# Rescheduling the node steps of a five-stage graph kernel, and moving one-hots from VectorE to ScalarE

### What does this kernel compute?

```python
x = ln(x + relu(segment_sum((x @ W[rel])[src] * norm * sigmoid((x @ wg[rel])[src]), dst)))      # L = 0
x = ln(x + segment_sum((x @ W.T + b)[col], row))                                               # L = 1
ei = concat([x[src], edge_attr])                                                               # L = 2
msg = sigmoid(ei @ Wg + bg) * (maximum(ei @ W1 + b1, 0) @ W2 + b2)
x = ln(x + ln(segment_sum(msg, dst) + x) * gamma + beta)
for layer in (a, b):                                                                           # L = 3, 4
    h = (y + segment_sum(y[col], row) / deg) @ W.T + b
    y = silu(ln(h) * g + beta)
x = ln(x + y)
```

### Which lines change?

- PE's transposes and product of the node step: after tiles 8 and 10 instead of 9 and 12 (L = 0, 1), after tiles 2 and 4 instead of 3 and 6 (L = 3, 4).
- DVE's use of the product: at j = 15 instead of 13 (L = 0, 1), at j = 9 instead of 7 (L = 3, 4), with the pieces behind it shifted by one or two; two of them now both at j = 13.
- L = 2: POOL's second power operation of a node step is done in the next turn, after the gather of j = 5.
- L = 2: the one-hots, made by DVE four tiles at a time with one comparison, are made by ACT two tiles at a time as relu(1 - |lane - local|), two Abs and one Relu.
- The table of blocks per tile gives block 48 instead of 0 for tiles behind the last one; DVE waits on `done` at j = 1 and after the last turn.

```diff
@@ -208,6 +208,7 @@
         acc_clear = sem("acc_clear")
         b2_clear = sem("b2_clear")
         located = sem("located")
+        apart = sem("apart")
         ones_in = sem("ones_in")
         rec_in = [sem(f"rec_in{i}") for i in range(RING)]
         gathered = [sem(f"gathered{i}") for i in range(U)]
@@ -255,6 +256,7 @@
             for k, v in (("at", 1), ("atc", 1), ("gp", 4), ("low", 2), ("core", 2), ("msg", 2), ("gs", U // 2), ("sig", 2)):
                 sp.sem_inc(e[k], v)
             sp.sem_inc(summed[2], 2)
+            sp.sem_inc(hot[2], PAIRS)
 
             for k, a in enumerate((src, dst, edge_type)):
                 load("edges", raw[:, k, :].bitcast(I32), a.rearrange("(p t) -> p t", p=EPP))
@@ -431,7 +433,7 @@
 
                 rw = WORDS[HALF[L]]
 
-                def turn(c):
+                def turn(c, second=False):
                     for j in range(BODY):
                         q_, s, r = j // CH, j % U, rec[:, j * rw:(j + 1) * rw]
                         if j % CH == 0:
@@ -450,15 +452,19 @@
                         pool.indirect_dma_start(out=G[:, s, 0:width], out_offset=None, in_=table,
                                                 in_offset=bass.IndirectOffsetOnAxis(ap=r[:, column:column + 1], axis=0))\
                             .then_inc(gathered[s], 16)
+                        if second and j == 5:
+                            deviation(c - (NODE + 1), 0, "var2", "std2", (c - NODE) * 2 - 1)
 
                 if L == 2:
                     with pool.Fori(0, NODE) as c:
                         turn(c)
-                    with pool.Fori(NODE, TURNS) as c:
-                        turn(c)
+                    turn(NODE)
+                    deviation(0, 0, "var", "std", 0)
+                    with pool.Fori(NODE + 1, TURNS) as c:
+                        turn(c, second=True)
                         deviation(c - NODE, 0, "var", "std", (c - NODE) * 2)
-                        deviation(c - NODE, 0, "var2", "std2", (c - NODE) * 2 + 1)
                     i = TURNS - NODE
+                    deviation(i - 1, 0, "var2", "std2", 2 * i - 1)
                     deviation(i, 0, "var", "std", 2 * i)
                     deviation(LASTB, 1, "var", "std", 2 * i + 1)
                     deviation(i, 0, "var2", "std2", 2 * i + 2)
@@ -624,7 +630,8 @@
                     ch.step(V.scalar_tensor_tensor(out=in_, in0=end[:, u], scalar=tcol[:, j:j + 1], in1=part_,
                                                    op0=ALU.is_gt, op1=ALU.mult))
                     ch.wait()
-                    ch.step(V.tensor_tensor(of_, in_, lane[:, u], ALU.mult))
+                    ch.step(V.scalar_tensor_tensor(out=of_, in0=lane[:, u], scalar=-float(LASTB), in1=in_,
+                                                   op0=ALU.add, op1=ALU.mult))
                     ch.wait()
                     ch.step(V.tensor_reduce(tbf[:, k, j:j + 1], of_, mybir.AxisListType.X, ALU.add))
                     if k == 0:
@@ -633,6 +640,8 @@
                         ch.wait()
                         ch.step(V.tensor_reduce(tbf[:, 2, j:j + 1], part_, mybir.AxisListType.X, ALU.add))
                     ch.wait()
+                ch.step(V.tensor_scalar(tbf[:, k, :], tbf[:, k, :], float(LASTB), None, ALU.add))
+                ch.wait()
                 if k == 0:
                     ch.step(V.tensor_scalar(tbf[:, 3, :], tbf[:, 0, :], float(P), None, ALU.mult))
                     ch.step(V.scalar_tensor_tensor(out=tbf[:, 2, :], in0=tbf[:, 2, :], scalar=float(SLOTS - P),
@@ -790,6 +799,8 @@
                         if j >= LAG:
                             add_tile(L, c * BODY + j - LAG, j - LAG, width, ps[(j - LAG) % 4])
                         if with_node:
+                            if j == 1:
+                                dve.wait_ge(done[L], c * BODY + BODY)
                             node(L, j, c - NODE, 0, None)
 
                 with dve.Fori(0, NODE) as c:
@@ -799,6 +810,7 @@
                     turn(c, True)
                     ch.leave(TURNS - NODE)
                 load_node(HALF[L])
+                dve.wait_ge(done[L], TILES + BODY)
                 for j in range(BODY + LAG):
                     node(L, j, TURNS - NODE, 0, None)
                     node(L, j, LASTB, 1, LASTB)
@@ -866,7 +878,7 @@
                     dve.wait_ge(S["xs"], i + 1)
                     dve.sem_inc(went_on, 1)
                     ch.step(V.tensor_tensor(X_(node_block() if b is None else b), xs[:, par, :], rows["beta"][:, :], ALU.add))
-                if j == 13:
+                if j == 15:
                     dve.wait_ge(S["mm"], i + 2)
                     dve.wait_ge(S["sto"], prev * 16 + 16)
                     V.tensor_tensor(st[:, par, 0:width], ps[4 + par][:, 0:width], bias, ALU.add).then_inc(S["st"], 1)
@@ -883,31 +895,31 @@
                         dve.wait_ge(S["sto"], prev * 16 + 16)
                     V.scalar_tensor_tensor(out=xs[:, par, :], in0=acc_(b), scalar=rdeg[:, bass.ds(b, 1)],
                                            in1=X_(b), op0=ALU.mult, op1=ALU.add).then_inc(S["xs"], 1)
-                if j == 7:
+                if j == 9:
                     dve.wait_ge(S["mm"], i + 2)
                     ch.step(V.tensor_tensor(h, ps[4 + par][:, 0:D], bias, ALU.add))
-                if j == 8:
+                if j == 10:
                     ch.wait()
                     dve.sem_inc(S["st"], 1)
                     statistics(par, h)
-                if j == 9:
+                if j == 11:
                     ch.wait()
                     moments(par, S["var"])
-                if j == 10:
+                if j == 12:
                     ch.step(scaled(par, t, h, g))
-                if j == 11:
+                if j == 13:
                     inverse(par, S["std"], i)
                     ch.wait()
-                if j == 12:
+                if j == 13:
                     shifted(par, t, t, be).then_inc(S["ts"], 1)
-                if j == 14:
+                if j == 15:
                     dve.wait_ge(S["sg"], i + 1)
                     if L == 3:
                         V.tensor_tensor(X_(node_block() if b is None else b), t, sg[:, par, :], ALU.mult).then_inc(S["ys"], 1)
                     else:
                         ch.step(V.tensor_tensor(h, t, sg[:, par, :], ALU.mult))
                 if L == 4:
-                    if j == 15:
+                    if j == 16:
                         dve.wait_ge(x3_in[par], 16 if par else i * 16 + 16)
                         ch.wait()
                         ch.step(V.tensor_tensor(h, h, x3b[:, par, :], ALU.add))
@@ -945,19 +957,16 @@
                     dve.wait_ge(S["std2"], i + 1)
                     normed(par, X_(node_block() if b is None else b), v_).then_inc(S["xs"], 1)
 
-            def hot_quad(c, i):
+            def locate(c, i):
 
                 par, h = i * CH // U, i * CH % U
-                dve.wait_ge(rec_in[i], c * PER[2] + (BEFORE[2] + PER[2]))
                 if h == 0:
+                    dve.wait_ge(rec_in[i], c * PER[2] + (BEFORE[2] + PER[2]))
                     dve.wait_ge(rec_in[i + 1], c * PER[2] + (BEFORE[2] + PER[2]))
+                    dve.wait_ge(hot[2], c * PAIRS + (U // 2 * (par + 1)))
                     dst_of = rec[:, par * U * RW:(par + 1) * U * RW].bitcast(F32).rearrange("p (t w) -> p t w", w=RW)[:, :, 2]
-                    V.tensor_tensor(local[:, par, :], dst_of, node0[:, bass.ds(c * BODY + par * U, U)], ALU.subtract)\
+                    V.tensor_tensor(local[:, par, :], node0[:, bass.ds(c * BODY + par * U, U)], dst_of, ALU.subtract)\
                         .then_inc(located, 1)
-                    dve.wait_ge(located, c * 2 + (par + 1 + TURNS * 2))
-                V.tensor_tensor(onehot[:, h:h + CH, :], lane[:, :].unsqueeze(1).broadcast_to([P, CH, P]),
-                                local[:, par, h:h + CH].unsqueeze(2).broadcast_to([P, CH, P]), ALU.is_equal)\
-                    .then_inc(hot[2], 1)
 
             def attr_low(c, i):
 
@@ -1012,7 +1021,7 @@
                     if node:
                         affine_then_norm(p, c - NODE, 0, None)
                     if p % 2 == 0:
-                        hot_quad(c, p // 2)
+                        locate(c, p // 2)
                         if not (last and p == PAIRS - 2):
                             attr_low(c, p // 2 + 1)
                     gate_sum(c, p)
@@ -1231,6 +1240,18 @@
                 act.wait_ge(e["gs"], c * PAIRS + (p + 1 + U // 2))
                 A.activation(sg2[:, p % 2, :], sg2[:, p % 2, :], ACT.Sigmoid).then_inc(e["sig"], 1)
 
+            def hot_pair(c, p):
+
+                h = 2 * p % U
+                act.wait_ge(located, c * 2 + (p // (U // 2) + 1 + TURNS * 2))
+                act.wait_ge(done[2], c * BODY + (2 * p + BODY - U + 2))
+                for t in range(2):
```

(17 more changed lines are left out.)

### What does the profiler show before the change?

The page is one execution under the profiler, slowest core; times in us unless marked ns, Lnnn a source line. Parts: engine busy times, 40 slices in busy tenths (PEclk is TensorE's granted clock), DMA queues, the critical chain, the costliest instruction groups (busy, mean ns, idle before and its releaser), DMA issues.

```text
span 7937.0 us, 126593 instructions
## 1 busy us (share of the span) xinstructions
PE 5261.3 (66%) x22602; PEld 3674.3 (46%) x22602; DVE 4314.0 (54%) x11911; ACT 1761.1 (22%) x3253; POOL 5040.0 (64%) x5181
## 2 busy tenths in 40 slices
PE   6999456665000666666999999999766666565565
PEld 3444234343000333334988888888533333333333
DVE  8600356565000455554777777777655555566665
ACT  3455011111000000000333333333111111132332
POOL 0577677777777667665444444445577777677775
PEclk9999688777555788877999999999877777777777
DMA  6454344444000333335544545545433434433434
GB/s 176 140 160 149 76 109 108 109 109 95 3 3 3 104 110 112 108 107 108 141 129 131 135 128 134 136 128 140 102 108 106 110 108 105 96 111 110 112 111 91
DMA packets 806728, 865.03 MB, mean 109 GB/s; under 512 B 582365, under 2 KB 627251, under 8 KB 794021
## 3 DMA queue, kind: packets, MB, share of 16 engines
q0 software_dynamic: 251904, 656.71, 31.5%
q1 hardware_dynamic: 498374, 60.19, 5.3%
q10 hardware_dynamic: 56412, 147.72, 5.0%
HBM read 713.27 MB, written 148.72 MB: 109 GB/s over the span
## 4 chain that ended last, share of the span: by engine, by line
PE 34%; issue 18%; POOL 13%; DVE 12%; DMA 11%; DVEq 11%; SPq 1%; POOLq 0%; ACT 0%; ACTq 0%
PE ps L1347 16%; POOL r_src L426 11%; DVEq L748 9%; PE ps L1429 5%; DVE acc L781 4%; PE ps L1440 3%; PE ps L1365 3%; DMA arena<-t_rel,rec 2%; DMA arena<-t_pg,rec 2%; DVE onehot L774 2%; DMA arena<-t_h,rec 2%; DMA arena<-t_x,rec 2%; PE ps L1406 2%; DMA arena<-t_y,rec 2%; POOL arena L450 1%
## 5 line engine op out<-in xcount | busy, mean ns | idle before, releaser
L1347 PE MATMUL ps<-arena,onehot 128*128 128x256 f32 (+1 forms) x4992 | 1897.7, 506 | 1915.0 <-DVE onehot L774 967.1
L1347 PEld LDWEIGHTS ps<-arena,onehot 128*128 128x128 f32 x4992 | 1083.7, 244 | 2673.0 <-issue 2040.6
L781 DVE TENSOR_TENSOR acc<-acc,ps 128x256 f32 (+1 forms) x3328 | 1394.4, 419 | 650.4 <-PE ps L1347 562.4
L774 DVE TENSOR_SCALAR onehot<-lane,rec 128x128 f32<-128x128 f32 x2496 | 715.8, 301 | 1188.9 <-DMA rec<-r_src 610.9
L426 POOL DMA_INDIRECT r_src<-scat x800 | 949.3, 1187 | 512.6 <-issue 508.9
L450 POOL DMA_INDIRECT arena<-t_pg,rec x832 | 803.7, 966 | 675.9 <-DMA rec<-r_dst 254.3
L450 POOL DMA_INDIRECT arena<-t_y,rec x832 | 795.5, 956 | 354.6 <-issue 196.7
L450 POOL DMA_INDIRECT arena<-t_h,rec x832 | 791.1, 951 | 350.8 <-DVE acc L781 181.0
L450 POOL DMA_INDIRECT arena<-t_rel,rec x832 | 789.2, 949 | 324.5 <-issue 192.3
L450 POOL DMA_INDIRECT arena<-t_x,rec x832 | 793.5, 954 | 296.5 <-issue 177.7
L1347 PE MATMUL ps<-arena,early 128*128 128x256 f32 x1664 | 619.3, 502 | 506.7 <-DVE early L771 298.5
(11 more groups left out here) (183 smaller groups left out, 8323.4 us busy)
## 6 DMA issues: line engine op xcount, KB each, us to landing
t_rel<-arena ACTq DMA_DIRECT2D x98, 1024.0 KB, 4.1
rec<-r_dst SPq DMA_DIRECT2D x1664, 3.0 KB
early<-in_edge_attr SPq DMA_DIRECT2D x832, 32.0 KB
arena<-t_rel,rec POOLq DMA_INDIRECT x832
arena<-t_h,rec POOLq DMA_INDIRECT x832
arena<-t_pg,rec POOLq DMA_INDIRECT x832
arena<-t_x,rec POOLq DMA_INDIRECT x832
arena<-t_y,rec POOLq DMA_INDIRECT x832
```

What stands on the lines that cost most here:

```text
L774: V.tensor_scalar(onehot[:, s, :], lane[:, :], node, None, ALU.is_equal).then_inc(hot[L], 1)
L781: V.tensor_tensor(a, a, bank[:, 0:width], ALU.add).then_inc(done[L], 1)
L1347: T_.matmul(ps[j % 4][:, 0:width], rows_of, G[:, j % U, 0:width], start=True, stop=True).then_inc(summed[L], 1)
```

### How fast was the old version?

| | |
|---|---|
| time, median of 3 | 7945.98 us (7940.73 to 7949.71) |
| the profiled execution: time, span | 7938.73 us, 7937.0 us |
| PE / PE weight load busy | 5261.3 us (66%) / 3674.3 us (46%) |
| DVE, ACT, POOL busy | 4314.0 us (54%), 1761.1 us (22%), 5040.0 us (64%) |
| chain by engine | PE 34%, issue 18%, POOL 13%, DVE 12%, DMA 11%, DVEq 11% |
| DMA | 865.03 MB, mean 109 GB/s |

### What was predicted before the run?

PE was taken to set the third stage's pace, standing still once per node turn for late gathers. Sum: 7946 - 90 - 90 - 35 + 5 (extra waits and table arithmetic) = 7736 us, between 7620 and 7870.

### Faster or slower?

New time over old: 0.9953, so close to no change.

The changed kernel takes 7908.54 us (median of 5, 7902.16 to 7922.67) against 7945.98 us (7940.73 to 7955.33): ratio 0.9953, 95% interval 0.994 to 0.9965, a gain of 37 us where 210 us were forecast. The profiled execution took 7922.67 us with a span of 7920.9 us.

What follows compares the result with a forecast made beforehand.

Steps and rivals of the forecast that it cites:

- Earlier gathers in the third stage: Third stage: six gathers issued before POOL's second power operation take 1.9 us off each of 47 turns, 90 us.
- One-hots on ACT, no charge: Third stage: one-hots leave DVE, three ACT operations a pair fit ACT's idle time, results needed one pair later; nothing charged.
- The feared slow side, ACT late for the relu: ACT's three operations delay next relu and transposed copy 0.6 us in 416 pairs: 250 us added, 7980 us; slower, chance 0.07.
- The wait for the product in the last two stages: Last two stages: DVE's wait of 1.4 us a turn vanishes, releasing gathers; some two thirds return, 90 us.
- The wait in the first two stages, a tenth back: First two stages: DVE's product wait, 3.8 us, falls at j=13 when PE waits for gathers anyway; a tenth returns, 35 us.

### Why was the prediction wrong?

The forecast was 7736 us; 7908.54 us were measured. The main cause is one step in the third stage: POOL's second power operation, which computes 1/std for DVE, was moved to a place where it waits for records that DVE itself frees only just before it needs the result. With that operation after the gather of tile 3 instead of tile 5 and nothing else altered, the changed kernel took 7723.88 us (the kernel before took 7931.75 us on the same chip).

That this time is near the forecast is luck. By stages of the profiled executions, that kernel won 139 us in the third stage where 90 were forecast, 14 us in the last two where 90 were, and 61 us in the first two where 35 were. And that the change came out faster, as forecast, rests on terms that the forecast put at nothing or put in other stages: the one-hots on ACT and the second stage outweighed the loss.

**Earlier gathers in the third stage, 90 us to be won: wrong in sign.** The step said that the change issues six gathers ahead of the second power operation, so that PE no longer waits for rows. That wait did go, to 5.1 us once in the changed kernel. These two lines are from the third stage of the kernel before (us in total, times, longest):

```profile
POOL arena L450 <- DMA rec<-r_dst: 254.3, 67, 6.2
PE ps L1406 <- DMA arena<-t_pg,rec: 101.7, 46, 5.4
```

But the step priced only what stands behind the power operation and not what it now stands behind. The gathers of tiles 4 and 5 need the next turn's records of tiles 4 to 7, and these are loaded only after DVE has added tiles 6 and 7 of the present turn, in its step for the seventh of the turn's eight pairs of tiles. DVE wants the result one step later, at the eighth pair, and waited 235.9 us in 46 times, 5.1 us each; PE in turn waited 112.6 us for DVE, 2.4 us each. Moved in this way alone the operation made the kernel 96 us slower (7931.75 to 8027.40 us); moved after tile 3, which needs no such record, it made the kernel 125 us faster (7943.29 to 7818.63 us). So the mechanism that the prediction saw was there, and larger than its 90 us: 133 us of stage time. PE's idle time in the stage fell by 99 us (148 to 49), and its busy time by 35 us for the same matmuls (1745 to 1710) at a granted clock of 1.00 instead of 0.98. What the prediction did not do is follow the new order to the engine that uses the result. The kernel before already showed POOL's wait for records: the first of the two lines above.

**One-hots on ACT, no charge: right that nothing is lost, wrong that nothing is won.** Alone they made the kernel 54 us faster (7931.75 to 7877.61 us), and the term put at nothing without a reason is the relief on DVE: DVE was 104 us less busy in the stage, PE's wait for gathered rows fell from 101.7 to 62.5 us, and POOL's wait for the moments from 321.8 to 303.1 us. That the relief on DVE is what brought this, and not the finer grain of two tiles instead of four, is argued and not shown by a run. With the power operation after tile 3 the one-hots on ACT are worth 5 us of stage time, within the scatter: PE is then idle for 45 of 1754 us, and little is left to win. The feared slow side, ACT late for the relu, did not come: ACT's operations took 386 and 509 ns, and it still waited 670.3 us for DVE in the changed kernel. The Trainium skill's page "ScalarE: Activation LUTs", section "Table sets: the hidden batching unit", says that cheap functions such as relu and abs are in every set; the trace agrees, with no table load listed in the third stage.

**The wait for the product in the last two stages, 90 us: mis-sized, 9 us in the changed kernel and 15 us with the new node steps alone.** DVE's wait of 133.2 us went. But DVE only runs on into the wait behind it. In the fourth stage, waits of the kernel before:

```profile
DVE acc L781 <- PE ps L1347: 196.9, 358, 5.3
...
POOL arena L450 <- DVE acc L781: 118.2, 282, 5.6
DVE st L888 <- PE ps L1365: 65.8, 47, 2.9
```

and of the changed kernel:

```profile
DVE acc L790 <- PE ps L1369: 264.9, 444, 5.3
...
POOL arena L452 <- DVE acc L790: 126.1, 300, 5.5
```

65.8 us less in front of the product's use, 68.0 us more in front of the adds, and POOL waits for adds as long as before; in the fifth stage it waits 157.9 us before and 171.2 us after. The step took two thirds of DVE's wait as won without asking what DVE would wait for next.

**The wait in the first two stages, a tenth back, 35 us: mis-sized, 60 us, all in the second.** The step said that where DVE waits for the product, after tile 13, PE waits for gathers anyway. In the second stage the product is 512 wide, and the chain of waits ran through it at the end of the turn, kernel before:

```profile
3314.62 2.87 DMA arena<-t_h,rec
...
3317.72 2.31 PE ps L1347 x4
3320.03 2.24 PE ps L1365 x4
```

PE spent 2.24 us on it after these rows had landed, and 1.7 to 3.4 us in four later turns of that stage. In the changed kernel the chain at the end of a turn goes from the rows to the tile's matmul and add, with no product:

```profile
3311.07 2.73 DMA arena<-t_h,rec
...
3314.02 0.71 PE ps L1369 x2
3314.95 0.43 DVE acc L790
```

Over the stage, POOL waited half as long for the adds that release its gathers, kernel before and changed kernel:

```profile
POOL arena L450 <- DVE acc L781: 181.0, 314, 4.5
```

```profile
POOL arena L452 <- DVE acc L790: 86.7, 216, 5.3
```

With DVE's use of the product put back to after tile 13, 45 of the 60 us stay, so most of the gain is PE's earlier product and not DVE's later use. In the first stage DVE's wait for the product, 145.6 us, went too, but POOL's waits for adds stayed (130.7 and 127.1 us) and so did the stage's time (1094.7 and 1094.3 us). The product is only 256 wide there; whether that is the reason was not tested.

**The sum.** Each part alone: node steps -79 us, one-hots -54 us, power operation +96 us, together -37 us; measured -37 us. The medians scatter by some 10 us, so this shows that the three parts add about as they stand, and not to the microsecond. The stage times of the third stage say less: alone the one-hots and the power operation changed it by -67 and +97 us, and both together lift it by 56 us (1887.7 us with the new node steps alone, 1944.1 us in the changed kernel). The 26 us between are no more than what these single profiled executions lie off their medians, 18 us below with the one-hots alone, 9 us below with the node steps alone, 14 us above in the other two. Against the forecast of -210 us, the power operation was 186 us worse than its term (+96 for -90), the node steps 46 us worse (-79 for -125), and the one-hots 54 us better.

### What carries over to other kernels?

When an operation is moved down an in-order queue, price both sides: what no longer waits for it, and what it now waits behind, traced to the engine that uses its result. Place it after the last instruction whose inputs are surely there; here two gathers later was the difference between 125 us won and 96 us lost. A wait taken from an engine that runs ahead is worth little if its next instruction waits for the same engine, as in the fourth and fifth stage; look for a wait that shrinks in the engine that sets the pace.

### What did the runs show of the hardware?

A short stop of PE cost more than the stop. Windows view of the changed kernel in the third stage, the stretch of the stop and the one behind it:

```profile
core 0: us, PE busy (x) PEld busy (x) DVE busy (x) ACT busy (x) POOL busy (x), PEclk, DMA share, GB/s
4501.50:4509.30 7.80, 5.79 (x47) 5.38 (x45) 2.95 (x7) 2.69 (x7) 2.71 (x4) 1.00 0.51 144
4509.30:4513.70 4.40, 4.40 (x19) 4.01 (x20) 3.15 (x8) 2.97 (x9) 2.03 (x2) 0.61 0.49 104
```

PE was idle for 2.0 of 7.8 us at a granted clock of 1.00 (2.4 GHz); then the clock was 0.61 in the mean of the next 4.4 us, between its levels of 1.2 and 2.4 GHz. The twelve matmuls with the second layer's weights (L1451) took 2.37 us instead of the 1.42 us of other pairs, and the four with the one-hots (L1462) 1.49 instead of 0.86 us: 1.6 us on top in this turn. Over the third stage, the profiled executions of the changed kernel and the one with the power operation after tile 3 differ by 190 us: 117 us of PE's idle time and 73 us of its busy time for the same work, with granted clocks of 0.96 and 1.00. The Trainium skill's page "TensorE: Matmul & The Clock Gate", section "What's actually happening", says that the clock has just two rates and follows how busy PE has been; these rows agree. They show the cost of pauses inside a stage that is nearly all matmul.
